# Attention block on one core: another order of the projection work at the start, and an earlier weight scale

**Profile.** How to read it: one execution, slowest core, us unless ns; L and a number is a source line. 1 busy time by engine, 2 the same in 40 slices (tenths; PEclk the granted TensorE clock), 3 DMA queues, 4 the chain that set the end, 5 groups by cost and what they waited for, 6 DMA issues and landing times.

```text
span 456.7 us, 8431 instructions
## 1 busy us (share of the span) xinstructions
PE 427.8 (94%) x3198; PEld 207.8 (46%) x3198; DVE 382.5 (84%) x497; ACT 314.6 (69%) x637; POOL 119.3 (26%) x188
## 2 busy tenths in 40 slices
PE   6989798799999999999999999999999999999872
PEld 2547344345334444455444534444354445534541
DVE  3878699789999999989889999999898988843576
ACT  2554675476478687777878788868887888779720
POOL 8979401100210210030222302021002002341653
PEclk9999999799999999999999999999999999999995
DMA  7422211110000001110000011100000000000001
GB/s 242 162 94 93 96 44 52 55 52 32 2 2 0 3 28 55 55 54 10 3 2 1 4 55 55 54 33 1 1 1 2 1 3 2 2 3 24 16 10 46
DMA packets 11575, 16.55 MB, mean 36 GB/s; under 512 B 1820, under 2 KB 6700, under 8 KB 11536
## 3 DMA queue, kind: packets, MB, share of 16 engines
q1 hardware_dynamic: 10448, 15.75, 9.6%
q0 software_dynamic: 1088, 0.28, 0.4%
HBM read 10.37 MB, written 5.24 MB: 34 GB/s over the span
## 4 chain that ended last, share of the span: by engine, by line
PE 76%; DVE 8%; issue 5%; ACT 4%; POOL 4%; DMA 2%; POOLq 0%; DVEq 0%; ACTq 0%
PE oP L1219 26%; PE sT L1204 23%; PE ring L1157 15%; DVE pmax L980 7%; ACT probs L909 4%; PE sT L1125 3%; PE ring L1228 2%; POOL rstd L791 1%; PE ring L1171 1%; PE oP L1125 1%; DMA qS<-mrows 1%; POOL probs L816 1%; PE ring L1167 1%; DVE cs L1066 1%; PE ring L1181 1%
## 5 line engine op out<-in xcount | busy, mean ns | idle before, releaser
L980 DVE TENSOR_REDUCE pmax<-ring 128x2 f32<-128x1024 f32 (+3 forms) x273 | 318.8, 1216 | 35.5 <-PE ring L1157 26.6
L909 ACT ACTIVATE probs<-sT 128x512 f32<-128x512 f32 (+1 forms) x552 | 275.8, 587 | 89.6 <-PE sT L1204 87.7
L1204 PE MATMUL sT<-qS,kS 64*128 64x512 f32 (+3 forms) x616 | 177.1, 419 | 3.5 <-DMA qS<-mrows 1.9
L1219 PE MATMUL oP<-probs,vP 128*9 128x512 f32 (+3 forms) x1296 | 145.3, 529 | 2.8 <-POOL probs L816 2.7
L1157 PE MATMUL ring<-kS,qS 64*128 64x512 f32 (+3 forms) x640 | 142.8, 412 | 3.9 <-DVE pmax L980 1.6
L1204 PEld LDWEIGHTS sT<-qS,kS 64*128 64x128 f32 x616 | 86.1, 186 | 96.5 <-ACT probs L909 81.4
L1157 PEld LDWEIGHTS ring<-kS,qS 64*128 64x128 f32 x640 | 68.7, 186 | 44.0 <-DVE pmax L980 26.4
L816 POOL TENSOR_SCALAR_AFFINE_SELECT probs<-probs 128x512 f32<-128x512 f32 x64 | 40.3, 636 | 170.4 <-ACT probs L909 170.3
L825 POOL DMA_DIRECT2D qS<-mrows x34 | 19.6, 579 | 121.0 <-DVE mrows L1000 120.8
L1219 PEld LDWEIGHTS oP<-probs,vP 128*9 128x9 f32 x1296 | 20.7, 88 | 48.1 <-issue 29.2
L1171 PEld LDWEIGHTS ring<-causal_x,ident_x 64*128 64x128 f32 x188 | 18.3, 186 | 0.0
(11 more groups left out here) (132 smaller groups left out, 220.7 us busy)
## 6 DMA issues: line engine op xcount, KB each, us to landing
qS<-q_parts SPq DMA_DIRECT2D x52, 64.0 KB
kS<-k_parts SPq DMA_DIRECT2D x52, 64.0 KB
cs<-rope_tables_dram SPq DMA_DIRECT2D x4, 512.0 KB, 6.7
q_parts<-qp SPq DMA_DIRECT2D x4, 512.0 KB, 2.9
k_parts<-kp SPq DMA_DIRECT2D x4, 512.0 KB, 2.8
x_sb<-in_L_attn_x_dram SPq DMA_DIRECT2D x4, 256.0 KB, 5.9
out_dram<-rot SPq DMA_DIRECT2D x2, 256.0 KB, 2.3
qS<-mrows POOLq DMA_DIRECT2D x30, 8.0 KB, 2.1
```

The source lines that it names most:

```text
L909: nc.scalar.activation(probs[:, J % PRING, heads[0]:heads[-1] + 1:2, lo:hi], score_bank(at)[:, 0:len(heads) * (hi - lo)].rearrange("p (h s ...
L980: nc.vector.tensor_reduce(dst, src, AX.X, ALU.max).then_inc(unit_free, 1)
L1204: last = nc.tensor.matmul(score_bank(at)[:, x * w:(x + 1) * w], kS[rows, b, j // TPC, hp, (j % TPC) * TOK:(j % TPC + 1) * TOK], qS[rows, b ...
L1219: last = nc.tensor.matmul(oP[VW * h:VW * h + VC, lo:hi], vP[:, j, HG * g + h, :], probs[:, J % PRING, h, lo:hi], start=j == 0, stop=j == T ...
```

**Old kernel.**

- median of 3 runs: 458.51 us (458.34 to 459.33)
- profiled execution, its own time: 458.51 us, span 456.7 us
- PE busy: 427.8 us (94%)
- DVE busy: 382.5 us (84%)
- ACT busy: 314.6 us (69%)
- POOL busy: 119.3 us (26%)
- mean granted TensorE clock: 0.982

**Task.**

```python
qkv = einsum('bsd,ed->bse', x, W_qkv)          # x is 1 x 2048 x 128
q, k = rope(q), rope(k)                        # 16 heads of width 8
scores = einsum('bhqd,bhkd->bhqk', q, k) / sqrt(8)
attn = softmax(where(causal, scores, -inf))
x = layernorm(x + einsum(attn, v) @ W_o.T)
w = clip(round(kernel / scale), -8, 7) * scale # scale = max|kernel| / 7
x = layernorm(x + x @ w + bias + (x @ a) @ b)
```

**Modification.** The fixed list is put in another order and given other modelled times: for chunk 2 the row picks move from 44.0 and 45.0 to 38.0 and 39.0, its projections from 21.5 and 28.0 to 29.0 and 30.0; the projections of chunk 3 move from 31.0 and 35.0 to 40.0 and 42.0; the transpose of chunk 2 moves behind the preparation of chunk 1; the values move later. The weight scale `W` is put behind the first `PV` of task 1 and no longer behind the third `PV` of task 3. `DRAM_READY` goes from 50 to 54. The search then runs over the new list, so events later in the launch can change places too. The arithmetic is the same.

```diff
@@ PROLOGUE
-            (0, 0, "R", 1, 1), (0, 0, "X", 2), (0, 0, "H", 1, 0), (0, 0, "T", 1, 0), (0, 0, "D", 0), (0, 0, "H", 1, 1), (0, 0, "T", 1, 1),
-            (21.5, 1.9, "P", 2, 0), (21.5, 0, "R", 2, 0), (24.8, 0.9, "E", 1, 0), (25.8, 0.9, "E", 1, 1), (26.0, 0, "D", 1),
-            (28.0, 1.9, "P", 2, 1), (28.0, 0, "R", 2, 1), (28.0, 0.6, "X", 3), (29.0, 0, "H", 2, 0), (29.0, 0, "T", 2, 0),
-            (31.0, 1.9, "P", 3, 0), (31.0, 0, "R", 3, 0), (31.0, 1.1, "V", 0), (33.0, 0, "H", 2, 1), (33.0, 0, "T", 2, 1),
-            (35.0, 1.9, "P", 3, 1), (35.0, 0, "R", 3, 1), (35.0, 1.1, "V", 1), (36.0, 0, "D", 2), (37.0, 1.1, "V", 2), (40.0, 1.1, "V", 3),
-            (44.0, 0.9, "E", 2, 0), (45.0, 0.9, "E", 2, 1), (45.0, 0, "H", 3, 0), (45.0, 0, "T", 3, 0), (48.0, 0, "H", 3, 1),
-            (48.0, 0, "T", 3, 1), (48.0, 0, "D", 3))
+            (0, 0, "R", 1, 1), (0, 0, "H", 1, 0), (0, 0, "T", 1, 0), (0, 0, "D", 0),
+            (0, 0, "H", 1, 1), (0, 0, "T", 1, 1), (22.0, 0.5, "X", 2), (25.5, 0.9, "E", 1, 0), (27.0, 0.9, "E", 1, 1),
+            (29.0, 1.8, "P", 2, 0), (29.0, 0, "R", 2, 0), (30.0, 1.8, "P", 2, 1), (30.0, 0, "R", 2, 1), (31.0, 0, "D", 1),
+            (32.0, 0, "H", 2, 0), (32.0, 0, "T", 2, 0), (33.0, 0, "H", 2, 1), (33.0, 0, "T", 2, 1), (33.0, 0.9, "V", 0), (34.0, 0.5, "X", 3),
+            (38.0, 0.9, "E", 2, 0), (39.0, 0.9, "E", 2, 1), (39.0, 0.9, "V", 1), (40.0, 1.8, "P", 3, 0), (40.0, 0, "R", 3, 0),
+            (42.0, 1.8, "P", 3, 1), (42.0, 0, "R", 3, 1), (43.0, 0, "D", 2), (44.0, 0, "H", 3, 0), (44.0, 0, "T", 3, 0),
+            (45.0, 0, "H", 3, 1), (45.0, 0, "T", 3, 1), (45.0, 0.9, "V", 2), (46.0, 0.9, "V", 3), (48.0, 0, "D", 3))
@@ schedule()
-        if event == ("PV", 3, 2):
+        if event == ("PV", 1, 0):
             out.append(("W",))
@@
-BEGIN, DRAM_READY = 20.5, 50.0
+BEGIN, DRAM_READY = 20.5, 54.0
```

**Forecast.** The prediction took TensorE to bound the kernel: 458.5 us, less 5.5 us of idle time and low clock won, plus 1.5 us of new idle time, gives 454.5 us, with a range of 450.5 to 459.0 us.

**Outcome.** Run time went up by 3.2%.

The change made the kernel slower: 472.87 us (469.56 to 473.60, four runs) against 458.42 us (457.42 to 459.33, four runs) for the kernel before. The ratio is 1.0322, with an interval from 1.0280 to 1.0364. The profiled execution has a span of 470.2 us and a mean granted TensorE clock of 0.959, where that of before has 456.7 us and 0.982.

The account below looks back on a forecast made before the run.

Parts of the forecast that it names:

- TensorE's losses before 100 us: TensorE idle 2.97 us (40 to 60 us), 1.59 us (60 to 80), 2.65 us (80 to 100): the only time to win.
- Chunk 2's rows are picked about 4 us earlier: Chunk 2's picks, keys at 45.35 us before: about 4 us earlier, so VectorE begins the chunk's maxima earlier.
- The wait of 1.93 us for the maxima's DMA: Second pass, until 84.68 us: its end wins 2 to 2.65 us idle and about 3.4 us clock, some 5.5 us.
- the lull: TensorE's 1.93 us wait for the DMA of chunk 2's maxima, until 84.68 us; the low clock was taken to follow.
- GpSimd's passes: Chunk 2's 10.2 us from about 30.5 us delay picks to about 41 us; chunk 3's end about 52 us; costs 1.5 us.
- The weight scale moves from one idle stretch of GpSimd to another: Weight scale on GpSimd, moved between two stretches where GpSimd is idle: claimed to cost nothing.
- The later loads: The later DRAM loads were claimed to have slack and cost nothing.
- The strongest rival named: TensorE idles 3 us near 40 to 50 us, low clock there, later lull stays: about 461 us; slower had 0.16.

**Why the prediction was wrong.**

The prediction was 454.5 us with a range of 450.5 to 459.0 us and 0.76 for faster; measured were 472.87 us, slower by 14.45 us. The cause has two parts. The early weight scale costs 7.1 us: with it alone put back the changed kernel took 465.77 us. The new list costs about the other 7.5 us: with the list alone changed the kernel took 466.31 us, against 458.80 us for the kernel before beside it. Most of the list's cost is that chunk 3's projections come late: with chunk 3's transpose and projections put early again in the otherwise unchanged order, and the weight scale put back, the kernel took 460.87 us, 4.9 us less than without these moves. The prediction put the first part at nothing and sized the second at 1.5 us.

- TensorE's losses before 100 us decide. This held in the main, though not to the end: TensorE's idle time rose by 4.8 us from 20 to 100 us and by 1.6 us from 100 to 160 us. But the prediction took these losses as something to win and gave new ones 1.5 us. TensorE's idle time from 20 to 60 us rose from 4.3 to 8.7 us, and 2.6 us of that rise lie before 40 us, where TensorE waits 2.5 us in all for VectorE's maxima and waited for none of them before: the new list has fewer projections between the products of the first pass there. With chunk 3's projections put early again these waits were 1.4 us.

- Chunk 2's rows are picked about 4 us earlier, so that VectorE begins and ends the chunk's maxima earlier. The pick of the keys moved by 2.05 us only (43.30 against 45.35 us), and the cast at the end of the maxima came at 83.60 us, 4.5 us later than the 79.10 us of before. This step failed, and its middle was left out: VectorE gets its scores from TensorE, which walks the list in order and stood 3.7 us at 54.9 us for a copy by ScalarE. VectorE was busy 14.01 us of 40 to 60 us and 16.85 us of 60 to 80 us, against 15.51 and 19.32 us before. That wait is only a part of it: without it, in the kernel with the weight scale and one ScalarE instruction moved back, the cast still came at 81.69 us, 2.6 us later than before. What makes up the rest was not taken apart.

- The wait of 1.93 us for the maxima's DMA goes, and with it the low clock after it, together some 5.5 us. The wait did shrink, to 0.15 us, but only because a longer one for the masks stood ahead of it (4.41 us until 90.64 us). The clock of 80 to 100 us fell from 0.83 to 0.67. With the weight scale put back that clock was 1.00, though TensorE still waited 1.4 us for the DMA; the low clock had come at 40 to 80 us instead (0.85 and 0.81). So the lull was never removed, and the runs don't show that the low clock follows from it alone.

- GpSimd's passes. Chunk 2 took it from 32.38 to 42.50 us, 10.1 us against the 10.2 us of the prediction, and the picks waited until 41.52 us as predicted. Then it went wrong: chunk 3's passes were put at about 52 us, as if they followed at once, and ended at 59.16 us. They could not follow at once, since the projections of chunk 3 stood in TensorE's queue behind the row picks that wait for chunk 2, and were reached at 47.12 us; GpSimd was idle for 6.56 us. One chain of waits had been counted once where it counts twice. The first exponential, put at 50 us, came at 59.17 us. ScalarE's queue made it worse: two copies that were ready stood behind a high part that waits for GpSimd. With that one instruction behind the first exponentials, and the weight scale put back, the kernel took 463.38 us against 465.77 us, a gain of 2.4 us, though the intervals of the two overlap. Projections that only stand earlier in the list, with the order searched anew, gave 470.09 us: there TensorE waited 3.96 us for the copy of their transpose.

- The weight scale moves from one idle stretch of GpSimd to another and costs nothing. This is the most expensive step that failed, 7.1 us. The idle stretch was real (13.8 us, from 57.8 to 71.6 us in the kernel before), but the length of the work was never read. GpSimd's rows in the kernel before:

```profile
71.58 0.63 POOL L816 TENSOR_SCALAR_AFFINE_SELECT probs<-probs 128x512 f32<-128x512 f32 x1 [13.81 <-ACT probs L909]
...
126.99 0.41 POOL L802 PARTITION_ALL_REDUCE wst<-wst  x1 [5.81 <-issue]
134.51 0.26 POOL L807 TENSOR_SCALAR wst<-wst 128x1 f32<-128x1 f32 x1 [7.11 <-issue]
134.88 1.05 POOL L809 TENSOR_SCALAR wst<-wst 128x1 f32<-128x1 f32 x3
```

The work is busy for 0.41 us in the reduction and 1.3 us after it, but from the first of its instructions at 121.1 us to the end of the last at 135.9 us it is 14.8 us. In the changed kernel it holds GpSimd for 20.6 us, from 67.98 to 88.63 us, past the moment (about 84 us) at which the maxima of the next task were there. Behind it stood three masks and those maxima, and TensorE waited 4.41 us for the masks. The Trainium skill ("GPSIMD Engine Reference", section 2.1, instruction dispatch) says that the first call of a freshly loaded kernel pays about 6 us for loading code, with no instruction to show for it. The trace before has 5.8 us of idle ahead of the reduction with no wait that the profile names, in agreement; the changed kernel has 8.4 us there, more than that figure, and a second such gap of 10.4 us behind it.

- The price is not a constant of the work. In the kernel before, the same move of the weight scale gave 460.60 us, a ratio of 1.0023 (0.9994 to 1.0053). The block ran there from 58.10 to 77.77 us and was over 3 us before the maxima came. The new list starts the second pass 11 us later and so starts the block 10 us later, while the maxima come only 3.4 us later (83.60 against 80.19 us).

- The later loads cost nothing. This held: 465.77 us with the new value and 466.31 us with the old one.

- The strongest rival named, a lull near 40 to 50 us with the low clock there and the later lull kept, at about 461 us, was right in kind and too small. The lull came at 54.9 to 58.7 us, the clock was 0.50 from 60 to 64 us, and in place of the later lull of 1.93 us came one of 4.41 us, for another reason: the weight scale, which this rival left out as well. Slower had been given a chance of 0.16.

What stays open: with the new list the clock is also low from 120 to 140 us (0.87 in the changed kernel, 0.83 with the weight scale put back, 1.00 before). TensorE waits there for VectorE's maxima, 2.5 us in all from 115 to 140 us against 0.2 us before, in the order that the search finds. No run put that part back by itself; it is one candidate for the 2 us by which the kernel with chunk 3 put early again is still above the one before, beside the late value blocks.

**What to carry to other kernels.**

Before work is moved into an idle stretch of an engine, read from the trace how long that work holds the engine from its first instruction to the next foreign one, gaps with no named releaser included, and compare its end with the next thing due on that engine. Where several engines walk one list in order, follow each queue for what stands behind a wait, not only the engine that waits: here two ready copies stood behind one cast, and a projection behind a pick. When a change moves an early start, ask what feeds the stream until its end.

**What the runs showed of the hardware that was not expected.**

The weight scale's gaps depend on where it runs. Ahead of the reduction and behind it the gaps were 5.8 and 7.1 us in the kernel before and 5.6 and 6.9 us with the weight scale put back, and 7.9 and 10.0 us or 8.4 and 10.4 us in the two kernels that have it early. In the changed kernel a pair of `MODIFY_POOL_CONFIG` instructions stands at the start of each gap; the first group is the reduction's, the second that of the multiply behind it:

```profile
L802 POOLq MODIFY_POOL_CONFIG  x2: 11/11/11, 67.9 to 68.0; - x2
```
```profile
L807 POOLq MODIFY_POOL_CONFIG  x2: 82/82/83, 76.8 to 76.8; - x2
```

The early place lies among the loads of chunk 3 and group 1 (50 GB/s from 66 to 90 us), the late one in a stretch with about 2 GB/s. That the loads lengthen the gaps fits both pairs and was not tested.

The clock's loss is not proportional to the wait ahead of it. After 3.72 us of waiting at 54.9 us the granted clock was at the lower of its two levels, 1.2 GHz, from 60 to 64 us, although TensorE was busy by then:

```profile
56.00:60.00 4.00, 1.11 (x6) 0.70 (x6) 1.41 (x2) 2.42 (x5) 4.00 (x5) 0.94 0.31 112
60.00:64.00 4.00, 4.00 (x17) 3.13 (x17) 3.26 (x3) 3.95 (x10) 1.53 (x3) 0.50 0.46 157
64.00:68.00 4.00, 4.00 (x22) 1.32 (x25) 2.63 (x4) 1.49 (x5) 1.27 (x2) 0.71 0.10 33
```

From 56 to 68 us the low clock gives away 3.4 us, as much as from 80 to 100 us in the kernel before, where the longest wait was 1.93 us. After the 4.41 us before 90.64 us the clock stayed low until about 100 us. The Trainium skill ("TensorE: Matmul & The Clock Gate", section "What's actually happening") puts it as "the default state is throttled, and activity releases the throttle"; the trace agrees, with a level of 0.50 for 4 us or more of a busy TensorE behind each of the two long waits.
